# A wait moved on GpSimd: the second input after a silu burst is made only when both scans with decays in SBUF have ended

## The chip, the cores and the metric

The program runs on all 8 cores of one Trainium2 chip. Each core works on one of four images (two cores to an image, each stores one half of it), and the cores do not talk to each other. The metric is device time in microseconds (us) of the slowest core. Before: 593.24 us, the median of three runs (591.52 to 594.45).

## The reference, cut to what matters

Four layers follow each other, each with a group norm and a residual. The first is a Mamba block in four directions (rows, columns, diagonal, antidiagonal); the other three are attention. The change touches the first only. Its core is a linear recurrence over the 1024 tokens, for 192 channels and 16 states in each direction:

```
def step(s, inp):
    xt, dtt, bt, ct = inp
    dA = jnp.exp(dtt[:, :, None] * A)                       # decay
    s = s * dA + (dtt * xt)[:, :, None] * bt[:, None, :]    # input dBx
    return (s, jnp.einsum('bds,bs->bd', s, ct))
```

## The kernel before, in words

Two directions are done at a time (64 channels of each make 128 partitions), so there are 2 x 3 = 6 tiles of 128 partitions by 1024 tokens, and 16 states each: 96 steps, numbered g = 0 to 95. Every engine has its own program, written out by hand in the order of the steps, and semaphores join them. One step is:

- SyncE loads a row of B, spread over the partitions, into one of 3 buffers `brep` (two DMAs, line 341). It waits until GpSimd has made the input of step g-3, which used the same buffer.
- GpSimd makes the input dBx(g) = dtx * brep, 128x1024, into one of 4 buffers (line 905). It waits for `brep`, and until the scan of step g-4, which read the same buffer, has ended. Between some inputs it does other work (`beside`), four instructions of softplus for a coming tile among it (lines 878 to 889).
- ScalarE makes the decays as exp(dt * A) in two halves into a ring of 3 halves in PSUM, `dA` (line 703).
- VectorE scans: hst = dA * hst + dBx over 1024 tokens (line 1031, or in two halves on lines 1034 and 1038 where the ring of decays wraps). Then it multiplies the scan before by C, `crep`, which lies in PSUM (line 1007).
- TensorE spreads C over the partitions into `crep` (line 474) and adds the products up over the states in `acc` (line 488). After every 16 steps VectorE gates the tile (line 1012).

ScalarE has three silu bursts, at steps 9, 30 and 64 (`SILU_AT`): it loads a function table, does three silus and loads the table of exp again. So that VectorE has decays in that time, ScalarE makes the decays of the next two steps (`AHEAD`: 10, 11, 31, 32, 65, 66) ahead of the burst, whole, into two buffers `dAx` in SBUF (line 714). The scans of these six steps (line 1027) read both the decays and the input from SBUF; all other scans read the decays from PSUM.

In steady running GpSimd is ahead as far as its ring allows: dBx(g) begins as soon as scan g-4 has ended. "Burst two" below is the pair of scans 31 and 32, "burst three" the pair 65 and 66, "burst one" the pair 10 and 11.

Of the kernel before, what the change touches and what calls it, by code (L numbers as in the profile page):

```python
# [44 lines left out]
DA_RING, H_RING, B_RING, R_RING = 3, 4, 4, 3  # L45
# [17 lines left out]
OUT_AT = {49 + 2 * n + q: (n, q) for n in range(4) for q in range(2)}  # L63
SILU_AT = {9: "z0", 30: "x1", 64: "z1"}
AHEAD = [at + n for at in SILU_AT for n in (1, 2)]
HALVES = [(g, h) for g in range(STEPS) if g not in AHEAD for h in range(2)]
FIRST = {g: q for q, (g, h) in enumerate(HALVES) if h == 0}
STORE_AT, CHI_AT, CAST64_AT, CAST96_AT, SUB_AT = 44, 40, 42, 47, {43: 0, 48: 1}
# [41 lines left out]
def mamba(nc, d, kept):  # L110
    x1, ident, gdev, eps = kept.x1, kept.ident, kept.gdev, kept.eps
    with ExitStack() as ctx:
# [6 lines left out]
        def sem(name):  # L119
            return ctx.enter_context(nc.semaphore(name))  # L120
# [135 lines left out]
        scan_done = sem("m_scan_done")  # L256
# [33 lines left out]
        def place(g):  # L290
            i, s = divmod(g, NS)
            return i, s, i // TILES, i % TILES
# [10 lines left out]
        def _(sp):  # L303
# [34 lines left out]
            def load_b(g):  # L338
                _, s, t, _ = place(g)
                for q in range(2):  # L340
                    sp.dma_start(brep[LO * q:LO * q + LO, g % R_RING, :],
                                 d["bc"][t, q * NS + s].partition_broadcast(LO)).then_inc(brep_in[g % R_RING], 16)
# [24 lines left out]
        def _(pe):  # L367
# [96 lines left out]
            def replicate(g):  # L464

                _, s, t, _ = place(g)
                if s == 0:
                    pe.wait_ge(ccast_done, 2 * (t + 1))
                    pe.wait_ge(pick_done, 1)
                    pe.wait_ge(gat_done, 2)  # L470
                if g:
                    pe.wait_ge(hC_done, g)
                for h in range(2):
                    mm = pe.matmul(half(crep, h), pick[:, s, :, :].rearrange("p i m -> p (i m)"), half(cpart[:, t, :], h),  # L474
                                   start=True, stop=True)
                mm.then_inc(crep_mm, 1)
# [157 lines left out]
        def _(act):  # L634
# [58 lines left out]
            def decay(q):  # L693

                g, h = HALVES[q]
                i, s, t, j = place(g)
                if s == 0 and h == 0:
                    act.wait_ge(dt_done, i + 1)
                if q >= DA_RING:
                    act.wait_ge(scan_done, HALVES[q - DA_RING][0] + 1)  # L700
                else:
# [4 lines left out]
            def decay_ahead(g):  # L706

                i, s, t, j = place(g)
                n = AHEAD.index(g)
                if s == 0:  # L710
                    act.wait_ge(dt_done, i + 1)
                if n >= 2:
                    act.wait_ge(scan_done, AHEAD[n - 2] + 1)
                nc.scalar.activation(dAx[:, n % 2, :], dt[:, i % DT_RING, :], ACT.Exp,
                                     scale=aneg[:, t, j, s:s + 1]).then_inc(ahead_done, 1)

            def decays(g):

                if g in AHEAD:
                    return  # L720
                if g:
                    decay(FIRST[g] + 1)
                n = g + 1
                while n in AHEAD:
                    decay_ahead(n)
# [127 lines left out]
        @block.gpsimd  # L853
        def _(pool):
            pool.memset(seq[:, :, 0:PAD], 0.0).then_inc(pad_set, 1)
            pool.wait_ge(pad_set, 1)
            pool.memset(seq[C:CB, :, PAD:PAD + L], 1.0).then_inc(pad_set, 1)
            pool.wait_ge(pad_set, 2)
            pool.memset(cres[BC:2 * BC, :], 0.0).then_inc(pad_set, 1)
            pool.wait_ge(w_ld, 16 * 6)  # L860
            pool.wait_ge(pad_set, 3)
            pool.tensor_copy(pick[:, :, :, :].rearrange("p s i m -> p (s i) m"),
                             pickf[:, :, :].rearrange("p s i -> p (s i)").unsqueeze(2).broadcast_to([P, 2 * NS, LO])).then_inc(pick_done, 1)

            pool.wait_ge(idx_done, 1)
            pool.wait_ge(tok_out, 16)
            for way in range(2):
                for kt in range(KT):
                    pool.indirect_dma_start(gat[:, way, kt, :], None, d["tok"],  # L869
                                            bass.IndirectOffsetOnAxis(idx[:, way, kt:kt + 1], 0)).then_inc(gat_in[way], 16)  # L870

            def beside(g):
                for i, first in SPLUS.items():
                    base = 2 * i + 1
                    tile = dt[:, i % DT_RING, :]
                    if g == first + 7:
                        pool.wait_ge(exp_done, 2 * i + 1)
                        pool.tensor_tensor(r_sp, e_sp, r_sp, ALU.subtract).then_inc(rest_done, 1)
                    if g == first + 8:
                        pool.wait_ge(rest_done, base + 1)  # L880
                        pool.wait_ge(relu_done, 2 * i)
                        pool.tensor_tensor(r_sp, tile, r_sp, ALU.add).then_inc(rest_done, 1)
                    if g == first + 9:
                        pool.wait_ge(rest_done, base + 2)
                        pool.wait_ge(ln_done, i + 1)
                        pool.tensor_tensor(tile, e_sp, r_sp, ALU.add).then_inc(dt_done, 1)
                    if g == first + 10:
                        pool.wait_ge(dt_done, i + 1)
                        pool.tensor_tensor(dtx[:, i % DTX_RING, :], tile, xh[:, i % XH_RING, :], ALU.mult).then_inc(dtx_done, 1)
                if g in SUB_AT:  # L890
                    q = SUB_AT[g]
                    if q:
                        pool.wait_ge(ccast_done, 3)
                    else:
                        pool.wait_ge(chi_done, 2)
                    pool.tensor_tensor(cres[:, :], cres[:, :], cpart[:, 1, :], ALU.subtract).then_inc(csub_done, 1)

            for g in range(1, STEPS):
                i, s, _, _ = place(g)
                if s == 0 or g == 1:  # L900
                    pool.wait_ge(dtx_done, i + 1)
                pool.wait_ge(brep_in[g % R_RING], 32 * (g // R_RING + 1))
                if g >= B_RING:
                    pool.wait_ge(scan_done, g - B_RING + 1)
                pool.tensor_tensor(dBx[:, g % B_RING, :], dtx[:, i % DTX_RING, :], brep[:, g % R_RING, :], ALU.mult).then_inc(dBx_done, 1)  # L905
                beside(g)


            pool.wait_ge(feat_out, 16 * (KT // 2))
            for kt in range(KT):  # L910
                pool.indirect_dma_start(back[:, kt, :], None, d["feat"],  # L911
                                        bass.IndirectOffsetOnAxis(inv[:, kt:kt + 1], 0)).then_inc(back_in[kt // (KT // 2)], 16)

        @block.vector
        def _(dve):
# [98 lines left out]
            splits = 0  # L1014
            for g in range(STEPS):
                i, s, _, _ = place(g)
                if g:
                    dve.wait_ge(dBx_done, g)
# [4 lines left out]
                out, inp = hst[:, g % H_RING, :], dBx[:, g % B_RING, :]  # L1023
                if g in AHEAD:
                    n = AHEAD.index(g)
# [953 lines left out]
```

## Time and profile before

| | |
|---|---|
| median of three runs | 593.24 us (591.52 to 594.45) |
| profiled execution, its own time | 593.07 us |
| span of its slowest core (core 3) | 591.3 us |
| spans of all cores | 583.9 to 591.3 us |
| VectorE, GpSimd, ScalarE, TensorE busy | 77%, 55%, 50%, 86% of the span |

The span runs from the first to the last instruction of a core; 1.8 us of the time of that execution lie outside it. Starts are in us from the start of the span. A timeline row gives the start, the time that the row covers, engine, line, operation, output<-inputs, shape and the number of instructions; in brackets is the idle time ahead of it and who ended it. Neighbours on one engine can overlap by up to 0.1 us in these rows.

### The profile page before, as it was taken

The page shows a single profiled execution, that of the slowest core. Times are in us where ns is not written, and L with a number is a line of the kernel's source. Part 1 is how long each engine was busy: PE and PEld are TensorE (multiplying, and loading weights), DVE is VectorE, ACT ScalarE, POOL GpSimd, SP SyncE. Part 2 cuts the span into 40 slices and gives each one's busy share as a digit, 9 for nine tenths or more (in the row PEclk, how much of TensorE's full clock was granted, in tenths as well). Part 3 has the DMA queues.
Part 4 walks back from the last instruction along what each step waited for, and adds up shares of the span by engine and source line. Part 5 has one row for each costly group of instructions (what it writes and reads, how often), then busy time and mean ns, then how long its engine had stood idle before and what let it go on. Part 6 is the DMA issues. An engine that isn't in the chain of part 4 may idle for free. (4 is left out here: it accounts for less than half of the span.)

```text
span 591.3 us, 6988 instructions; the slowest of 8 cores (583.9 to 591.3 us)
## 1 busy us (share of the span) xinstructions
PE 505.8 (86%) x2426; PEld 267.5 (45%) x2426; DVE 454.6 (77%) x450; ACT 296.6 (50%) x565; POOL 325.1 (55%) x217
## 2 busy tenths in 40 slices
PE   4895696999997976799979776987999989999996
PEld 3432232323322322355323222542666786986794
DVE  1557799999999989899998999999834435553552
ACT  1558557356364483574576433443114524674274
POOL 3157699868975689889865987770330006000300
PEclk9897699999999999899978999999999998899888
DMA  8327855563574564745864377531115000000000
GB/s 200 81 59 133 191 150 152 145 177 90 157 189 136 136 148 110 177 112 147 182 162 106 93 188 182 144 104 37 40 39 199 1 1 1 3 1 1 3 1 14
DMA packets 22355, 61.99 MB, mean 105 GB/s; under 512 B 7184, under 2 KB 8016, under 8 KB 22064
## 3 DMA queue, kind: packets, MB, share of 16 engines
q1 hardware_dynamic: 21552, 60.36, 39.4%
q0 software_dynamic: 768, 1.18, 1.3%
q8 instruction: 19, 0.31, 0.2%
q14 instruction: 16, 0.13, 0.1%
HBM read 59.50 MB, written 1.25 MB: 103 GB/s over the span
## 5 line engine op out<-in xcount | busy, mean ns | idle before, releaser
L905 POOL TENSOR_TENSOR m_dBx<-m_dtx,m_brep 128x1024 f32<-128x1024 f32 x95 | 226.4, 2394 | 58.3 <-DMA m_brep<-bc 18.2
L488 PE MATMUL m_acc<-m_hst,ident 128*128 128x512 f32 x384 | 188.1, 614 | 1.6 <-DVE m_zs L1012 1.5
L703 ACT ACTIVATE m_dA<-m_dt,m_aneg 128x512 f32<-128x512 f32 x180 | 117.3, 682 | 133.7 <-DVE m_hst L1031 86.7
L1031 DVE TENSOR_TENSOR_SCAN m_hst<-m_dA,m_dBx 128x1024 f32<-128x1024 f32 x60 | 136.9, 2282 | 8.4 <-ACT m_dA L703 5.2
L1007 DVE TENSOR_TENSOR m_hst<-m_hst,m_crep 128x1024 f32<-128x1024 f32 x96 | 114.7, 1195 | 2.6 <-PE m_crep L474 2.6
L474 PE MATMUL m_crep<-m_cpart,m_pick 128*128 128x512 bf16 x192 | 60.1, 396 | 60.6 <-DVE m_hst L1007 55.4
L488 PEld LDWEIGHTS m_acc<-m_hst,ident 128*128 128x128 f32 x384 | 75.2, 197 | 67.1 <-issue 49.5
L1567 POOL COPY t_xw<-t_xnp 97x100 f32<-97x100 f32 (+2 forms) x66 | 15.5, 283 | 101.4 <-DVE t_xnp L1682 101.4
L474 PEld LDWEIGHTS m_crep<-m_cpart,m_pick 128*128 128x128 bf16 x192 | 11.9, 98 | 128.0 <-DVE m_hst L1007 98.4
L1038 DVE TENSOR_TENSOR_SCAN m_hst<-m_dA,m_hst,m_dBx 128x512 f32<-128x512 f32 x30 | 38.5, 1282 | 1.2 <-ACT m_dA L703 0.2
L1034 DVE TENSOR_TENSOR_SCAN m_hst<-m_dA,m_dBx 128x512 f32<-128x512 f32 x30 | 36.4, 1213 | 2.2 <-POOL m_dBx L905 2.2
L1620 ACT ACTIVATE t_pr<-t_sc,t_nmx 128x100 f32<-128x100 f32 (+3 forms) x78 | 28.8, 373 | 5.1 <-DVE t_nmx L1756 5.1
L869 POOL DMA_INDIRECT m_fe<-tok,m_idx x16 | 16.9, 1056 | 18.2 <-DMA tok<-m_dt 14.1
L407 PE MATMUL m_work<-m_seq,m_wconv 97*64 97x512 f32 x96 | 25.9, 618 | 0.0
L1027 DVE TENSOR_TENSOR_SCAN m_hst<-m_dAx,m_dBx 128x1024 f32<-128x1024 f32 x6 | 23.9, 3977 | 0.9 <-POOL m_dBx L905 0.9
L1347 PE MATMUL t_ps_t<-ident 128*128 128x128 f32 x140 | 23.0, 327 | 0.0
L1347 PEld LDWEIGHTS t_ps_t<-ident 128*128 128x128 f32 x140 | 20.9, 234 | 1.7 <-issue 1.5
L911 POOL DMA_INDIRECT m_tmp<-feat,m_inv x8 | 8.1, 1007 | 24.4 <-DMA feat<-m_fe 22.6
L1640 ACT COPY t_pT<-t_ps_t 100x512 f32<-100x512 f32 (+3 forms) x22 | 11.4, 519 | 18.3 <-PE t_ps_t L1500 18.2
L499 PEld LDWEIGHTS m_work<-m_wout,m_zs 128*128 128x128 f32 x84 | 14.5, 190 | 9.3 <-issue 7.4
L1488 PE MATMUL t_ps_t<-t_wqkv,t_xw 97*100 97x64 f32 (+2 forms) x156 | 17.8, 256 | 0.0
L499 PE MATMUL m_work<-m_wout,m_zs 128*128 128x192 f32 x84 | 16.5, 327 | 0.8 <-DVE m_zs L1051 0.8
(276 smaller groups left out, 722.5 us busy)
## 6 DMA issues: line engine op xcount, KB each, us to landing
m_brep<-bc SPq DMA_DIRECT2D x192, 256.0 KB, 4.3
t_table<-in_table SPq DMA_DIRECT2D x1, 1526.0 KB, 7.8
m_cw<-in_convw SPq DMA_DIRECT2D x2, 672.0 KB, 7.1
t_table<-in_table SPq DMA_DIRECT2D x1, 1045.5 KB, 10.1
m_cres<-m_bcs SPq DMA_DIRECT2D x6, 128.0 KB, 2.6
m_hst<-in_w_in SPq DMA_DIRECT2D x1, 672.0 KB, 5.8
m_wout<-in_wout SPq DMA_DIRECT2D x1, 576.0 KB, 10.4
m_brep<-in_inv_flip SPq DMA_DIRECT2D x1, 512.0 KB, 3.7
```

What stands on the lines that cost most here:

```text
L407: mm = pe.matmul(dst[LO * i:LO * i + LO], wconv[:, i, n, LO * j:LO * j + LO], seq[:, 2 * t + i, n + HALF * h:n + HALF * (h + 1)], start=n ...
L474: mm = pe.matmul(half(crep, h), pick[:, s, :, :].rearrange("p i m -> p (i m)"), half(cpart[:, t, :], h), start=True, stop=True)
L488: mm = pe.matmul(half(acc, h), ident[:, :], half(hst[:, g % H_RING, :], h), start=s == 0, stop=s == NS - 1)
L499: mm = pe.matmul(out[:, q * 2 * C:(q + 1) * 2 * C], y[:, j, bass.ts(2 * n + q, P)], wout[:, t, j, :], start=j == tiles[0], stop=j == tiles ...
L703: nc.scalar.activation(dA_half(q), half(dt[:, i % DT_RING, :], h), ACT.Exp, scale=aneg[:, t, j, s:s + 1]).then_inc(dA_done, 1)
L905: pool.tensor_tensor(dBx[:, g % B_RING, :], dtx[:, i % DTX_RING, :], brep[:, g % R_RING, :], ALU.mult).then_inc(dBx_done, 1)
L1007: dve.tensor_tensor(h, h, crep[:, :], ALU.mult).then_inc(hC_done, 1)
L1031: dve.tensor_tensor_scan(out, dA[:, a:a + L], inp, 0.0, ALU.mult, ALU.add).then_inc(scan_done, 1)
L1034: dve.tensor_tensor_scan(half(out, 0), dA_half(FIRST[g]), half(inp, 0), 0.0, ALU.mult, ALU.add).then_inc(scan_mid, 1)
L1038: dve.tensor_tensor_scan(half(out, 1), dA_half(FIRST[g] + 1), half(inp, 1), out[:, HALF - 1:HALF], ALU.mult, ALU.add).then_inc(scan_done, 1)
L1347: pe.matmul(bank[:, 0:P], ident[:, :], ident[:, :], start=True, stop=True)
L1620: e = nc.scalar.activation(pr[0:rows, n % DEEP, i * nk:(i + 1) * nk], sc[0:rows, n % DEEP, i * nk:(i + 1) * nk], ACT.Exp, bias=nmx[0:rows, ...
```

## The change

No instruction is added, removed or moved; the order on every engine is that of before. One semaphore value changes for two instructions. `HELD` is AHEAD[2] + 3 = 34 and AHEAD[4] + 3 = 68. The input of step 34 waited for 31 ended scans (the last of them scan 30) and waits for 33 (scan 32); the input of step 68 waited for scan 64 and waits for scan 66. In both cases those are the two scans with decays in SBUF. Burst one is left as it was.

```diff
+HELD = [AHEAD[n] + B_RING - 1 for n in (2, 4)]
...
-                if g >= B_RING:
+                if g in HELD:
+                    pool.wait_ge(scan_done, g - B_RING + 3)
+                elif g >= B_RING:
                     pool.wait_ge(scan_done, g - B_RING + 1)
                 pool.tensor_tensor(dBx[:, g % B_RING, :], dtx[:, i % DTX_RING, :], brep[:, g % R_RING, :], ALU.mult).then_inc(dBx_done, 1)
```

## Rows read from the trace of the kernel before

**Rows 1.** The page's costliest groups: VectorE's scans with decays in SBUF.

```profile
L1027 DVE TENSOR_TENSOR_SCAN m_hst<-m_dAx,m_dBx 128x1024 f32<-128x1024 f32 x6 | 23.9, 3977 | 0.9 <-POOL m_dBx L905 0.9
```

**Rows 2.** Busy PE, PEld, DVE, ACT, POOL over the 96 steps; clock, DMA share, GB/s.

```profile
60.00:420.00 360.00, 301.82 (x862) 120.68 (x862) 343.09 (x233) 183.71 (x263) 273.41 (x116) 0.96 0.54 140
```

**Rows 3.** Timeline of VectorE at burst two, core 3.

```profile
174.30 3.62 DVE L1027 TENSOR_TENSOR_SCAN m_hst<-m_dAx,m_dBx 128x1024 f32<-128x1024 f32 x1
...
178.95 3.60 DVE L1027 TENSOR_TENSOR_SCAN m_hst<-m_dAx,m_dBx 128x1024 f32<-128x1024 f32 x1
...
183.59 2.28 DVE L1031 TENSOR_TENSOR_SCAN m_hst<-m_dA,m_dBx 128x1024 f32<-128x1024 f32 x1
```

**Rows 4.** Timeline of GpSimd at burst two, core 3: inputs 33 to 35.

```profile
169.85 2.37 POOL L905 TENSOR_TENSOR m_dBx<-m_dtx,m_brep 128x1024 f32<-128x1024 f32 x1 [0.39 <-DVE m_hst L1031]
173.41 2.36 POOL L905 TENSOR_TENSOR m_dBx<-m_dtx,m_brep 128x1024 f32<-128x1024 f32 x1 [1.20 <-DVE m_hst L1038]
178.06 2.35 POOL L905 TENSOR_TENSOR m_dBx<-m_dtx,m_brep 128x1024 f32<-128x1024 f32 x1 [2.29 <-DVE m_hst L1027]
```

**Rows 5.** Timeline of VectorE at burst three and behind it, core 3.

```profile
299.61 4.17 DVE L1027 TENSOR_TENSOR_SCAN m_hst<-m_dAx,m_dBx 128x1024 f32<-128x1024 f32 x1
...
305.94 2.48 DVE L1027 TENSOR_TENSOR_SCAN m_hst<-m_dAx,m_dBx 128x1024 f32<-128x1024 f32 x1
...
312.93 1.22 DVE L1007 TENSOR_TENSOR m_hst<-m_hst,m_crep 128x1024 f32<-128x1024 f32 x1 [0.95 <-PE m_crep L474]
...
317.20 1.22 DVE L1007 TENSOR_TENSOR m_hst<-m_hst,m_crep 128x1024 f32<-128x1024 f32 x1 [0.85 <-PE m_crep L474]
```

**Rows 6.** Timeline of GpSimd at burst three, core 3: inputs 67 to 69.

```profile
296.95 4.68 POOL L905 TENSOR_TENSOR m_dBx<-m_dtx,m_brep 128x1024 f32<-128x1024 f32 x2 [0.95 <-DMA m_brep<-bc]
303.92 2.36 POOL L905 TENSOR_TENSOR m_dBx<-m_dtx,m_brep 128x1024 f32<-128x1024 f32 x1 [2.29 <-DVE m_hst L1027]
```

**Rows 7.** Timeline at burst one, core 3: scan 10, and GpSimd's inputs around it.

```profile
95.37 6.74 DVE L1027 TENSOR_TENSOR_SCAN m_hst<-m_dAx,m_dBx 128x1024 f32<-128x1024 f32 x1 [0.88 <-POOL m_dBx L905]
...
92.99 6.98 POOL L905 TENSOR_TENSOR m_dBx<-m_dtx,m_brep 128x1024 f32<-128x1024 f32 x3
100.78 12.41 POOL L905 TENSOR_TENSOR m_dBx<-m_dtx,m_brep 128x1024 f32<-128x1024 f32 x4 [0.82 <-DMA m_brep<-bc]
```

**Rows 8.** Line 1027 alone at bursts two, three, core 7: DVE busy, clock, DMA.

```profile
170.00:190.00 20.00, 7.22 (x2) 1.00 0.57 153
295.00:315.00 20.00, 6.09 (x2) 0.91 0.51 137
```

**Rows 9.** Timeline of ScalarE behind the silus of burst two, core 3.

```profile
179.49 1.30 ACT L703 ACTIVATE m_dA<-m_dt,m_aneg 128x512 f32<-128x512 f32 x2
```

**Rows 10.** TensorE at burst three, core 3: timeline row; window (columns of rows 2).

```profile
304.95 1.03 PE L474 MATMUL m_crep<-m_cpart,m_pick 128*128 128x512 bf16 x2 [2.80 <-DVE m_hst L1007]
...
305.00:310.00 5.00, 4.90 (x7) 1.46 (x8) 5.00 (x4) 1.07 (x2) 2.71 (x2) 0.50 0.45 114
```

**Rows 11.** Spans and mean granted clock of two cores.

```profile
core 3: 591.3 us, clock 0.954
...
core 7: 589.5 us, clock 0.956
```

**Rows 12.** Timeline of GpSimd behind burst three, core 0, and of VectorE at scan 76.

```profile
301.46 2.36 POOL L905 TENSOR_TENSOR m_dBx<-m_dtx,m_brep 128x1024 f32<-128x1024 f32 x1 [2.29 <-DVE m_hst L1027]
...
312.85 2.35 POOL L878 TENSOR_TENSOR m_tmp<-m_tmp 128x1024 f32<-128x1024 f32 x1 [2.14 <-ACT m_tmp L816]
...
329.02 6.99 POOL L905 TENSOR_TENSOR m_dBx<-m_dtx,m_brep 128x1024 f32<-128x1024 f32 x3
...
332.90 1.21 DVE L1034 TENSOR_TENSOR_SCAN m_hst<-m_dA,m_dBx 128x512 f32<-128x512 f32 x1
```

**Rows 13.** Time from issue to landing of the `brep` loads, core 0, 296 to 325 us.

```profile
DMA to landing us min/median/max: 3.4/4.0/4.8
```

**Rows 14.** The same of 255 to 295 us.

```profile
DMA to landing us min/median/max: 3.4/4.5/6.5
```

## The prediction, made before the run

> **What bounds the kernel now.** I read the page first, for the costly groups, then the busy time by stage, then the timelines of VectorE and GpSimd side by side at the three bursts, and last ScalarE, TensorE and the loads there, to see who would be late next. In the stretch of the 96 steps VectorE is busy 343.09 of 360 us, GpSimd 273.41, TensorE 301.82 [rows 2]: VectorE sets the pace, and a microsecond taken out of one of its instructions there comes off the end, so long as no other engine becomes late. The six scans with decays in SBUF take 3977 ns in the mean [rows 1], against 2.28 us for the same shape with decays in PSUM [rows 3]. They are the ones that the change is about.
>
> Their lengths follow GpSimd. At burst two, input 34 runs from 173.41 to 175.77 and scan 31 from 174.30: 1.47 us in common, and the scan takes 3.62. Input 35 runs from 178.06 to 180.41 and scan 32 from 178.95: 1.46 in common, 3.60 long [rows 3, 4]. At burst three inputs 67 and 68 end at 301.63 and scan 65 begins at 299.61: 2.02 in common, 4.17 long; input 69 ends at 306.28 and scan 66 begins at 305.94: 0.34 in common, 2.48 long [rows 5, 6]. At burst one GpSimd is busy until 99.97 and scan 10 begins at 95.37: 4.60 in common, 6.74 long [rows 7]. Length less common time is 2.15, 2.14, 2.15, 2.14 and 2.14 us. So while GpSimd works, such a scan stands still, and GpSimd does not: its inputs take 2.35 to 2.37 [rows 4]. Where GpSimd comes second it is the one that waits: four inputs at burst one take 12.41 us, 3.10 each [rows 7].
>
> **The change, part by part.** Input 34 (68) now begins when scan 32 (66) has ended, so nothing of GpSimd lies beside the four scans of bursts two and three, if inputs 33 and 67 are done by then. Input 33 is done at 172.22 and scan 31 begins at 174.30; input 67 is done at 299.30 (half of its row) and scan 65 begins at 299.61 [rows 3 to 6].
>
> The price of an undisturbed scan is in no row. From below it is the 2.14 that the five subtractions give; from above the least disturbed one, 2.48 [rows 5]. I take 2.145, since five cases with 0.34 to 4.60 us in common agree within 0.01. On core 3 the four scans take 3.62 + 3.60 + 4.17 + 2.48 = 13.87 us and would take 8.58: 5.29 less. On core 7 they take 7.22 + 6.09 = 13.31 [rows 8]: 4.73 less. The other cores look like core 7 or lie between. With 2.48 for each the gains would be 3.95 and 3.4; with the 2.28 us of a scan with decays in PSUM, the nearest of other kinds, 4.75 and 4.2.
>
> The Trainium skill (SBUF — State Buffer, section Who interferes with whom) says that a VectorE instruction with two SBUF inputs and a GpSimd instruction that reads SBUF exclude each other, that whoever comes first keeps the port for its whole length, and that the other stops fully rather than slowing. By that rule a scan's own length is its length less the common time, and the sum is 5.29 and 4.73; if the two engines shared a port's bandwidth instead, the subtraction would tell nothing and the sum could go by the 2.28. The traces bear the rule out in both directions.
>
> What the wait delays. Behind input 34 on GpSimd stand inputs 35 and on; behind it on SyncE stand the loads, since the load for step 37 waits for input 34. I put the new times on core 3's clock. From the end of one scan to the start of the next, with the product with C between them, go 1.03 us; with a gate as well 2.16 [rows 3, 5]. So scan 31 runs from 174.30 to 176.44, scan 32 from 177.5 to 179.6, and scan 33 from 180.65 (before: 183.59). Input 34 runs from 179.75 to 182.1, 35 to 184.5, 36 to 186.8. The load for 37 is issued at 182.1. With 4.8 us, the longest landing behind burst three [rows 13], since there are two DMAs to issue, its data are there at 186.9 and input 37 is done at 189.3. VectorE needs 34 at 185.1 (scan 33 and 2.16 later) and 37 three steps, 10 us, after that. GpSimd needs 2.35 us for a step and VectorE 2.28 + 1.03 = 3.31, so it is as far ahead as before by about step 40. Cost: nothing; the cover is the three inputs that the ring holds.
>
> ScalarE's burst is the next thing to be late at burst two. The second half of the decays of step 33 is the first of the two at 179.49, done at 180.14 [rows 9], and scan 33 would begin at 180.65: 0.5 us to spare, so nothing again. If this cover were gone, each 0.1 us that ScalarE is late would cost 0.1.
>
> A second gain on core 3. While VectorE stood still TensorE had nothing to do for 2.80 us, and after it the granted clock was 0.50, which is 1.2 GHz [rows 10]; two products with C then waited for TensorE, 0.95 and 0.85 us [rows 5]. With scan 65 at 2.14 us that idle time shrinks by 2.03, to 0.8. That the clock then stays up is my choice; I expect full clock and these 1.80 us back. Core 7 has no such waits.
>
> The sum. Core 3 [rows 11]: 591.3 - 5.29 - 1.80 = 584.2. Core 7: 589.5 - 4.73 = 584.8, now the slowest of the eight. So the gain of the slowest core lies between 4.73, which every core has, and 591.3 - 584.8 = 6.5, all of what core 3 can give before core 7 sets the time. The lower end would be true where the slowest core of a run had lost nothing to its clock. I take the middle, 5.6. The profiled execution took 593.07 us, 0.17 under the median; 593.24 - 5.6 = 587.6 us.
>
> **The rivals.** A difference under 0.5% (3.0 us) is about what a measurement of this kernel cannot tell from none.
>
> *GpSimd is late at the softplus of burst three, and part of the gain turns into a wait for its inputs.* On core 0 the four softplus instructions and inputs 73 to 78 run without a gap from 312.85; input 76 ends at 331.35 and scan 76 begins at 332.90 [rows 12]: 1.5 us to spare. In the new kernel (VectorE 1.8 earlier there) input 68 begins at 299.65 where, in step with VectorE, input 70 began at 301.46. Input 71 must await a load issued at 302.0. With 4.8 us for it, inputs 71 and 72 follow each other from 306.8 to 311.5, and the softplus, which in step would begin at 311.05, begins 0.45 late. That fits into the 1.5. With the landing of 6.5 that an earlier stretch shows [rows 14], it would begin 2.15 late and scan 76 would wait 0.65. For: GpSimd has no idle time there to catch up. Against: landings are short just behind the burst. Its time is 593.24 - 4.73 + 0.65 = 589.2. Chance 0.12.
>
> *Slower: the same lateness, grown.* To cost more than the change brings, and 3.0 besides, GpSimd would have to be 1.5 + 4.7 + 3.0 = 9.2 us late at input 76, a load of 4.8 + 9.2 - 0.45 = 13.5 us against at most 6.5. Its time is 596.5 or more. Chance 0.04.
>
> *The first input is late and does the harm instead.* Input 67 is not held, and on core 3 it ended only 0.31 us ahead of scan 65; GpSimd there waited for its load just before [rows 6]. By the exclusion in rows 7 each microsecond of input 67 beside the scan costs VectorE one, at most 2.36. The skill's rule, that the first comer keeps the port, says the same. For: that margin. Against: the scan is not moved against the loads, which follow the same steps. 593.24 - 4.73 + 2.0 = 590.5. Chance 0.05.
>
> *The change does nothing*, the scans being slow for what they read. The 3.6 us is the same on most cores, which speaks for it; scan 66 at 2.48 us, of the same shape and operands, speaks against it strongly. 593.2. Chance 0.03.
>
> *TensorE becomes the bound or its clock falls after all*: two waits as on core 3 stay, or arise on the slowest core, 0.95 + 0.85, and 593.24 - 4.73 + 1.0 to 1.8 gives 590. Chance 0.08.
>
> **How the numbers follow.** My forecast holds 0.68, and 587.6 is its time, with 585.6 (all of 7.1 and a little) to 589.8 (undisturbed scans at 2.48) as its own range. With the first rival and the TensorE one the range for 8 in 10 goes from 585.5 to 590.5. Faster by over 0.5% means below 590.3: the forecast, and most of these two, 0.82. Within 0.5%: the rest of them, the late input 67 and no effect, 0.14. Slower: 0.04.
>
> **What the next profile would show.** Right: four scans of line 1027 at 2.1 to 2.2 us in bursts two and three, and two of burst one as long as before; GpSimd idle for some 7 us ahead of inputs 34 and 68, released by line 1027; no wait of VectorE for line 905 behind the bursts; the granted clock of core 3 full at burst three. Wrong: scans that stay near 3.6 (then GpSimd was not the cause); a wait of VectorE for line 905 near scan 76, or for line 703 at scan 33; or all as forecast in the steps and the time back in the attention layers, which the change does not touch and whose clock differs from core to core.

## The result, and the profile after

The changed kernel takes 589.1 us, against 593.15 for the kernel before (medians of 20 runs each, taken together). Four of the changed kernel's runs fell into a slower state of the chip, so all ratios and the medians from here on are of fast runs alone, in which its median is 588.06 us. The ratio is 0.991 with a 95% interval of 0.9882 to 0.9939: 5.3 us faster, with an interval of 3.6 to 7.0. Predicted were 587.6 us and a gain of 5.6. The profiled execution took 591.17 us; its slowest core is core 0, with a span of 589.4.

The scans with decays in SBUF (line 1030 now), on core 0: duration as least, median and greatest (in ns), and who waited for them.

```profile
L1030 DVE TENSOR_TENSOR_SCAN m_hst<-m_dAx,m_dBx x6: 2281/2284/4439, 98.4 to 301.7; 128x1024 f32<-128x1024 f32 x6
...
  POOL m_dBx L908: 16.5, 2
```

Four of the six take 2.28 us, and GpSimd waits twice for them, 16.5 us in all. In the timeline of VectorE at burst two, where [rows 3] stood at 3.62 and 3.60:

```profile
175.09 2.29 DVE L1030 TENSOR_TENSOR_SCAN m_hst<-m_dAx,m_dBx 128x1024 f32<-128x1024 f32 x1
...
178.40 2.28 DVE L1030 TENSOR_TENSOR_SCAN m_hst<-m_dAx,m_dBx 128x1024 f32<-128x1024 f32 x1
...
181.72 2.28 DVE L1034 TENSOR_TENSOR_SCAN m_hst<-m_dA,m_dBx 128x1024 f32<-128x1024 f32 x1
```

and GpSimd beside it, where [rows 4] had an input beside each scan. Input 34 now begins when scan 32 has ended, after an idle time of 7.82 us, and inputs 34 to 37 follow without a gap:

```profile
170.64 2.37 POOL L908 TENSOR_TENSOR m_dBx<-m_dtx,m_brep 128x1024 f32<-128x1024 f32 x1 [0.53 <-DVE m_hst L1034]
180.83 9.33 POOL L908 TENSOR_TENSOR m_dBx<-m_dtx,m_brep 128x1024 f32<-128x1024 f32 x4 [7.82 <-DVE m_hst L1030]
```

To see where the time came from on every core, and not on the slowest alone, I took the starts of the 96 scans from VectorE's timelines (the profiled executions before and after, 8 cores each) and subtracted:

| from the start of scan | before, us | after, us | difference |
|---|---|---|---|
| 31 to 40 | 34.10 to 34.12 | 31.44 to 31.45 | -2.66 or -2.67 on all eight |
| 40 to 65 | 90.23 to 91.21 | 90.24 to 91.13 | -0.95 to +0.89, in the mean -0.15 |
| 65 to 80 | 53.58 to 53.60 on six cores, 54.04, 56.22 (core 3) | 52.07 or 52.08 on seven, 52.37 | -1.5 on five, -1.23, -1.97, and -4.15 on core 3 |
| 80 to 95 | 52.05 to 52.07 | 52.05 to 52.08 | none |

So every core gains 2.66 at burst two, and at burst three 1.52 as a rule: 4.18 us, of which only core 6 gives some back (its 65 to 80 took 52.37 us, see below). The interval of 3.6 to 7.0 us holds these 4.2 and the 5.6 predicted alike. The stretch from scan 0 to 31 is not touched and differs by up to 5.8 us between the two executions, either way, and the attention layers by up to 5.5: that is why two single profiles cannot be compared by their spans.

Behind burst three GpSimd and VectorE on core 0 stand like this (GpSimd's inputs 68 to 70, its softplus, inputs 76 to 79; then VectorE's scan 76), to be read against [rows 12]:

```profile
304.10 6.98 POOL L908 TENSOR_TENSOR m_dBx<-m_dtx,m_brep 128x1024 f32<-128x1024 f32 x3 [8.70 <-DVE m_hst L1030]
...
316.17 2.36 POOL L879 TENSOR_TENSOR m_tmp<-m_tmp 128x1024 f32<-128x1024 f32 x1
...
332.35 9.30 POOL L908 TENSOR_TENSOR m_dBx<-m_dtx,m_brep 128x1024 f32<-128x1024 f32 x4
...
335.54 1.22 DVE L1037 TENSOR_TENSOR_SCAN m_hst<-m_dA,m_dBx 128x512 f32<-128x512 f32 x1
```

Input 76 is done at 334.7 (332.35 and 2.33), and scan 76 begins at 335.54: 0.9 us to spare where it was 1.5. The softplus begins 18.95 us after scan 65 (297.22) where it was 19.80 (312.85 less 293.05); in step with VectorE it would be 18.28. It is 0.67 late on this core, and hidden.

On core 6 it is not. There inputs 71 and 72 waited 0.74 and 0.77 us for their loads, the softplus began 20.04 us after scan 65 (294.16), which is 1.76 late, and scan 76 had 1.5 to spare:

```profile
314.20 2.35 POOL L879 TENSOR_TENSOR m_tmp<-m_tmp 128x1024 f32<-128x1024 f32 x1
...
332.77 1.22 DVE L1037 TENSOR_TENSOR_SCAN m_hst<-m_dA,m_dBx 128x512 f32<-128x512 f32 x1 [0.22 <-POOL m_dBx L908]
```

VectorE waited 0.22 us for input 76, as the first rival of the prediction has it.

### The profile page after: what moved, and what is told of

Its sections match the earlier page's. It is cut to its first block and busy times, and to the rows that moved or that the text cites. A ratio compares the mean times of both kernels' runs of the same rounds, so it can differ in the third digit from the quotient of the medians.

```text
span 589.4 us, 6972 instructions; the slowest of 8 cores (578.1 to 589.4 us)
## 1 busy us (share of the span) xinstructions
PE 504.0 (86%) x2410; PEld 269.5 (46%) x2426; DVE 449.2 (76%) x450; ACT 296.7 (50%) x565; POOL 325.8 (55%) x217
## 5 line engine op out<-in xcount | busy, mean ns | idle before, releaser
L908 POOL TENSOR_TENSOR m_dBx<-m_dtx,m_brep 128x1024 f32<-128x1024 f32 x95 | 227.0, 2402 | 54.3 <-DVE m_hst L1030 16.5
L489 PE MATMUL m_acc<-m_hst,ident 128*128 128x512 f32 x384 | 185.5, 607 | 2.0 <-DVE m_zs L1015 2.0
L475 PE MATMUL m_crep<-m_cpart,m_pick 128*128 128x512 bf16 x176 | 56.1, 394 | 60.4 <-DVE m_hst L1010 51.1
L1350 PE MATMUL t_ps_t<-ident 128*128 128x128 f32 x140 | 20.3, 299 | 0.0
L1491 PE MATMUL t_ps_t<-t_wqkv,t_xw 97*100 97x64 f32 (+2 forms) x156 | 19.6, 271 | 0.0
L1491 PEld LDWEIGHTS t_ps_t<-t_wqkv,t_xw 97*100 97x100 f32 (+2 forms) x156 | 18.7, 191 | 0.3 <-issue 0.2
L1350 PEld LDWEIGHTS t_ps_t<-ident 128*128 128x128 f32 x140 | 18.2, 208 | 1.3 <-issue 1.0
L1526 PE MATMUL t_ps_s<-t_pT,t_vk 100*32 100x64 f32 (+8 forms) x300 | 16.0, 232 | 1.6 <-ACT t_pT L1643 1.6
```

The costliest lines, as they stand in the source:

```text
L489: mm = pe.matmul(half(acc, h), ident[:, :], half(hst[:, g % H_RING, :], h), start=s == 0, stop=s == NS - 1)
L1350: pe.matmul(bank[:, 0:P], ident[:, :], ident[:, :], start=True, stop=True)
L1491: mm = pe.matmul(v_bank[0:nk, i * 2 * HP:(i + 1) * 2 * HP], xw[:, first:first + nk], wqkv[0:C + 1, layer, col:col + 2 * HP], start=True, s ...
L1526: mm = pe.matmul(img[:, first:first + step * (len(rr) - 1) + 1:step, c0:c0 + step * (n_cols - 1) + 1:step], vk[0:nk, n % DEEP, i * 2 * HP ...
```

## The experiments

Theory A: a scan with both operands in SBUF stands still while GpSimd reads SBUF, and what GpSimd then makes later is hidden by the ring (the inputs that lie ready in the 4 buffers). Rivals B are named run by run. The stage times below are worked out from scan starts as above, over eight cores.

**Burst two alone.**

```diff
-HELD = [AHEAD[n] + B_RING - 1 for n in (2, 4)]
+HELD = [AHEAD[n] + B_RING - 1 for n in (2,)]
```

> Only burst two is held (input 34); burst three as before. Theory A (a scan with both operands in SBUF stands still while GpSimd works on SBUF; undisturbed it takes 2.28 us; what GpSimd then makes later is hidden): scans 31 and 32 at 2.28 us each and 65 and 66 at about 3.6 and 2.5; from the start of scan 31 to that of scan 40 31.45 us on every core, as with the whole change, against 34.11 before; from scan 65 to scan 80 53.6 as before. The time falls by about 2.7 us, to 590.5. Rival B (part of the gain comes from the loads and inputs falling differently later on): the stretch from 40 to 65 or from 65 to 80 changes by a microsecond or more on all cores.

Measured: 31 to 40 31.44 or 31.45 us on seven cores; 65 to 80 53.6 on five, the others 53.17 to 54.71; 40 to 65 90.3 to 90.8 on seven and 93.1 on one, so no shift on all cores, as rival B wanted it. The ratio to the kernel before is 0.9962 (0.9934 to 0.999), -2.3 us. The hold at burst two is worth what its stage shows, by itself. On core 3 31 to 40 took 31.67: scan 31 was 2.51 us long, as its first input was late (see below).

**Waiting for one scan of the two.**

```diff
-                    pool.wait_ge(scan_done, g - B_RING + 3)
+                    pool.wait_ge(scan_done, g - B_RING + 2)
```

> Inputs 34 and 68 wait for the first of the two scans (31, 65) and not for the second. Theory A: scan 31 at 2.28 us, but then inputs 34 and 35 are both free to go, run back to back for 4.7 us and scan 32 stands still through both: about 5.9 us. The two together 8.2 against 7.22 before, so from scan 31 to scan 40 about 35.1 us, worse than before (34.11); burst three likewise about 7.1 against 6.09, from scan 65 to 80 about 54.6. The time is 2 us over the kernel before. Rival B (each held scan gains by itself, half the wait is half the gain): scan 32 at 3.6, 32.8 us from 31 to 40, 52.1 to 53.3 from 65 to 80, and 590 to 591 in all.

Measured: 32.77 to 32.79 us and 52.28 or 52.29, ratio 0.9966 (0.9933 to 0.9999). The rival's numbers for the stages are right, and mine, that this would be worse than before, are wrong. VectorE and GpSimd on core 3:

```profile
173.83 2.28 DVE L1030 TENSOR_TENSOR_SCAN m_hst<-m_dAx,m_dBx 128x1024 f32<-128x1024 f32 x1
...
177.15 3.62 DVE L1030 TENSOR_TENSOR_SCAN m_hst<-m_dAx,m_dBx 128x1024 f32<-128x1024 f32 x1
```

```profile
176.26 11.28 POOL L908 TENSOR_TENSOR m_dBx<-m_dtx,m_brep 128x1024 f32<-128x1024 f32 x4 [4.50 <-DVE m_hst L1030]
```

Input 34 began 0.89 us ahead of scan 32, which then took 1.34 more than 2.28. But the scan went on when that one input ended, and it was input 35 that waited: four inputs took 11.28 us where four undisturbed ones take 9.33 (above). So it is one instruction of GpSimd that holds a scan up here, not all that are ready behind it. At burst one scan 10 was held up by two inputs (4.6 us in common [rows 7]; the second of them began some 2.3 us behind the scan), and once by three (a scan 10 of 9.05 us on one core of the next kernel). Why the turn changes hands at the first end here and later there, these runs do not tell.

**GpSimd writes beside the scans, and reads nothing.** Six memsets ahead of inputs 34 and 68; `extra` only orders them.

```diff
                 if g in HELD:
+                    pool.wait_ge(scan_done, g - B_RING + 1)
+                    for n in range(6):
+                        pool.memset(dBx[:, g % B_RING, :], 0.0).then_inc(extra, 1)
+                        pool.wait_ge(extra, 6 * HELD.index(g) + n + 1)
                     pool.wait_ge(scan_done, g - B_RING + 3)
```

> The changed kernel, with six memsets of 128x1024 added on GpSimd ahead of inputs 34 and 68, into the buffer of that input, while scans 31, 32 (65, 66) run; they write SBUF and read nothing. In the start-up of the program a memset of 32x1024 took 0.94 us, so six cover about 6 us. Theory A1 (only GpSimd's reads of SBUF hold up such a scan): the four scans stay at 2.28 us, 31.45 us from scan 31 to 40 and 52.1 from 65 to 80, perhaps 0.5 more where input 34 comes later. Theory A2 (any GpSimd instruction on SBUF holds it up): scans 31 and 65 take 4 us or more, and 31 to 40 takes 33 or more.

Measured: 31.44 or 31.45 us on all cores; 52.07 or 52.08 on six, 53.04 and 54.21 on two; ratio 0.9933 (0.9899 to 0.9968). Core 0, VectorE and then GpSimd:

```profile
169.84 2.29 DVE L1035 TENSOR_TENSOR_SCAN m_hst<-m_dAx,m_dBx 128x1024 f32<-128x1024 f32 x1
173.16 2.29 DVE L1035 TENSOR_TENSOR_SCAN m_hst<-m_dAx,m_dBx 128x1024 f32<-128x1024 f32 x1
```

```profile
168.94 6.01 POOL L908 MEMSET m_dBx<- 128x1024 f32 x6 [1.16 <-DVE m_hst L1046]
```

GpSimd was busy from 168.94 to 174.95, over the whole of one scan and most of the other, and neither was longer. On the two cores with a longer stage scan 65 took 2.39 and 3.06 us, but not for the memsets: input 67, a product, still ran for its first 0.24 and 0.90 us. Scan 76 waited 0.78 and 0.82 us for its input there besides. So a busy GpSimd is not the cause, nor is its writing. What the product does and the memset does not is to read SBUF; an instruction that reads one tensor instead of two was not run.

**GpSimd reads early, and the hold stays.** The same place, with two more products of input 34 (68) instead of the memsets.

```diff
+                    for n in range(2):
+                        pool.tensor_tensor(dBx[:, g % B_RING, :], dtx[:, i % DTX_RING, :], brep[:, g % R_RING, :], ALU.mult).then_inc(extra, 1)
+                        pool.wait_ge(extra, 2 * HELD.index(g) + n + 1)
```

> The changed kernel, with the product of input 34 (68) made twice more on GpSimd as soon as scan 30 (64) has ended, into the same buffer, ahead of the held one: the reading and writing of before beside the scans, and the hold as well. Theory A: the scans are held up again, scan 31 by both (about 6 us) or scans 31 and 32 by one each (3.6 and 3.6); from scan 31 to 40 34.1 to 35.2 us, from 65 to 80 53.6 to 55.9. Rival B (the gain is from the later order of inputs and loads, not from the idle GpSimd): scans at 2.3 and 31.5 us as in the changed kernel, since input 34 itself is made at the same time.

Measured: 33.76 to 34.35 us, and 53.39 to 57.21; ratio 0.9991 (0.9958 to 1.0024). At burst two input 34 itself still waits for scan 32, as in the changed kernel, and most of the gain is gone. The scans there are 3.62 and 3.27 us on six cores: one product beside each, the second of which had to wait for scan 31 (core 0):

```profile
172.55 6.65 POOL L908 TENSOR_TENSOR m_dBx<-m_dtx,m_brep 128x1024 f32<-128x1024 f32 x2 [1.19 <-DVE m_hst L1046]
```

The two scans are 2.3 us longer than in the changed kernel, and so is the stretch from 31 to 40. So it is the idle GpSimd that brings the time, not the later order of inputs and loads. Burst three does not show it as clearly, since the added work makes others late there: on core 3 scans 65 and 66 took 2.29 and 2.28 us, and 65 to 80 still 54.42, with waits of 1.33 us for decays and 0.80 for an input; on core 6, with 57.21, VectorE waited 2.96 us at once for TensorE. The ratio holds all of this.

**One scan longer.** This prices the cover.

```diff
-                    pool.wait_ge(scan_done, g - B_RING + 3)
+                    pool.wait_ge(scan_done, g - B_RING + 4)
```

> The wait of inputs 34 and 68 made one scan longer: until scan 33 (67) has ended. It tells how much the ring of inputs still hides. Theory A (the cover is the inputs that the ring holds; behind it VectorE waits, and at burst three the softplus of GpSimd has about 1 us to spare): at burst two the product and the gate take 2.2 us against 2.5 until input 34 is there, so scan 34 waits 0.3 us and 31 to 40 takes 31.8; at burst three scan 68 waits 1.5 us for its input and scan 76 perhaps 0.8 more, 65 to 80 takes 53.5 to 54.4. The time 2 us over the changed kernel. Rival B (GpSimd has no slack at all behind a burst: the lateness stays and grows): 33 us or more from 31 to 40 and 55 or more from 65 to 80.

Measured: 31.82 or 31.83 us, and 54.75 to 56.21; ratio 1.0007 (0.9974 to 1.0039). VectorE on core 0, its waits for inputs:

```profile
184.73 2.29 DVE L1034 TENSOR_TENSOR_SCAN m_hst<-m_dA,m_dBx 128x1024 f32<-128x1024 f32 x1 [0.29 <-POOL m_dBx L908]
...
311.73 2.29 DVE L1034 TENSOR_TENSOR_SCAN m_hst<-m_dA,m_dBx 128x1024 f32<-128x1024 f32 x1 [1.43 <-POOL m_dBx L908]
...
340.39 1.22 DVE L1037 TENSOR_TENSOR_SCAN m_hst<-m_dA,m_dBx 128x512 f32<-128x512 f32 x1 [0.83 <-POOL m_dBx L908]
```

The three waits came where they were expected and in the sizes expected (scans 34, 68 and 76). Burst three cost 2.7 to 4.1 against the changed kernel where I expected 1.5 to 2.3: on core 0 a product waited 0.57 us for TensorE besides, on core 3 scan 72 waited 1.64 us for its decays. On four cores it took the 55 or more that rival B wanted, though its 33 or more at burst two did not come, and the lateness did not grow on: 80 to 95 took 52.05 to 52.08 as before. From 40 to 65 it took 91.0 to 94.6 us (90.2 to 91.1 after the change), which I had not expected; as single cores of other kernels also reach 92 to 94 there, how much of it the longer wait made is not shown. I expected 2 us over the changed kernel; the whole gain is gone.

**Holds at burst one.** The changed kernel again, and three kernels that add to it: input 13 held like the others; inputs 11 and 12 held, each until the scan before it has ended; input 12 alone.

```diff
+HELD = [AHEAD[n] + B_RING - 1 for n in (0, 2, 4)]
```

```diff
+                if g in AHEAD[1:2] or g == AHEAD[1] + 1:
+                    pool.wait_ge(scan_done, g)
```

```diff
+                if g == AHEAD[1] + 1:
+                    pool.wait_ge(scan_done, g)
```

> The changed kernel once more, as the base for the next three, which add a hold at burst one to it. Theory A: 31.45 us from scan 31 to 40 and 52.1 from 65 to 80 on nearly every core; from scan 10 to 31 75 to 80 us by core, as in the kernel before, since burst one is not held. The time 4 to 6 us under the kernel before.

> The same rule at burst one too: input 13 also waits until scans 10 and 11 have ended. Theory A (GpSimd is late there, and inputs 11 and 12 do most of the harm; the hold of 13 spares scan 11 alone): scan 10 stays at 2.9 to 6.7 us by core, scan 11 goes from 3.26 to 2.28; from scan 10 to 31 about 1.0 us less where scan 10 is the same (78.9 becomes 77.9 where it takes 6.74). The time 1 us under the changed kernel, less than the runs can tell. Rival B (GpSimd has no time to give where it is late): VectorE waits for an input behind the burst, and 10 to 31 grows.

> The changed kernel, and at burst one input 11 waits for scan 10 and input 12 for scan 11. Theory A: both scans take 2.28 us, but VectorE waits for inputs 11 and 12, which take 2.4 us each behind the scan against 1.0 for the product: scan 12 begins about 9.6 us after scan 10, against 12.1 where scan 10 took 6.74 and 8.3 where it took 2.96. From scan 10 to 31 about 76.4 on the late cores (78.9 before) and up to 76.4 on the early ones (75.2). The time 1 to 2.5 us under the changed kernel, if the slowest core is a late one. Rival B (what counts is when GpSimd has made the inputs up to 16, since it is late until then): 10 to 31 stays at 78.9 or grows on the late cores.

> The changed kernel, and at burst one input 12 alone waits for scan 11. Theory A: scan 10 is held up by input 11 only, at most 4.5 us long; scan 11 takes 2.28; scan 12 then waits for input 12 and begins at most 10.3 us after scan 10 (12.1 where it took 6.74 before). From scan 10 to 31 at most 77.2 on the late cores, 75 on the early ones. Rival B as for the hold of 11 and 12: no less than 78.9 on the late cores.

| kernel | scan 10, us | scan 10 to 31, us | median, us | ratio to before (95%) |
|---|---|---|---|---|
| changed, again | 4.43 to 6.75 | 76.6 to 79.0 | 587.67 | 0.9919 (0.9891 to 0.9947) |
| and input 13 | 2.95 to 6.75 | 75.2 to 78.9 | 587.12 | 0.9937 (0.9914 to 0.9959) |
| and inputs 11, 12 | 2.28 or 2.29 | 76.5 on seven, 77.0 | 587.97 | 0.9927 (0.9908 to 0.9947) |
| and input 12 | 2.95 to 4.18 | 75.7 to 77.3 | 586.52 | 0.991 (0.9878 to 0.9941) |

The kernel before, run with them, took 592.36. For inputs 11 and 12 the stretch from 10 to 31 came as forecast (76.4), and for 12 nearly so (77.3 at most for 77.2, and 75.7 for 75 on the earliest core): about 2 us off the late cores, with waits of VectorE in place of the stalls. The early cores lose by it, 76.5 where they take 75.2 without the hold. For 13 the expected microsecond was missing on two late cores, one of which waited 0.94 us for TensorE instead. In the times none of the three can be told from the changed kernel. Another loss shows on core 7 of the kernel with inputs 11 and 12 held, in the rows of scan 31 and of inputs 32 and 33:

```profile
174.55 3.83 DVE L1032 TENSOR_TENSOR_SCAN m_hst<-m_dAx,m_dBx 128x1024 f32<-128x1024 f32 x1
```

```profile
171.54 4.69 POOL L910 TENSOR_TENSOR m_dBx<-m_dtx,m_brep 128x1024 f32<-128x1024 f32 x2 [1.91 <-issue]
```

Input 33 ended at 176.23, 1.68 us into scan 31, which is 1.55 longer for it. The first input is not held, and a late one does what the second did.

## Why the prediction was right, and where its sizes were off

The time fell, by about as much as forecast and for the cause named, but one term of the sum was too large, another stays open, and one cover did not hold on every core.

**The cause**, that such a scan stands still while GpSimd works, was right, and narrower than I put it: reads do it, and writes do not. The Trainium skill (SBUF — State Buffer, section Who interferes with whom) says that a VectorE instruction with two SBUF inputs contends with a GpSimd instruction that reads SBUF, not with one that only writes; the memsets here agree, with scans of 2.29 us beside 6.01 us of them. The prediction also took from the Trainium skill that the first comer keeps the port, and saw that borne out in both directions. Scan 32 of the kernel that waits for one scan fits, and scan 10 on core 3 does not: it stood still for an input that began some 2.3 us behind it [rows 7].

**The price of an undisturbed scan** was the mis-sized term: I took 2.145 us from five subtractions and it is 2.284, the 2.28 of the scan with decays in PSUM, which I had named as the nearest row and set aside. With it the common gain is 4.2, as I had worked out, and as measured (4.18), not 4.73. The five agreed because they share one error: 3.62 less 2.284 is a stall of 1.336 where the rows have 1.47 in common, 4.17 gives 1.886 for 2.02, and 2.48 gives 0.196 for 0.34. Each time 0.13 or 0.14 us, as if a row of GpSimd ended that much after it had let go of the scan; the rows do not show why.

**The slowest core's extra** is the term that stays open: 0.9 us over the common gain, from what core 3 had lost to its clock. That part came true on core 3, whose stage from 65 to 80 fell by 4.15. TensorE's idle time at burst three is 0.91 us there, where I had said 0.8, and the clock, 0.50 in [rows 10], is full at the same steps, with 1.00 in the windows from 295 to 305:

```profile
295.50 0.61 PE L475 MATMUL m_crep<-m_cpart,m_pick 128*128 128x512 bf16 x2 [0.91 <-DVE m_hst L1010]
```

```profile
300.00:305.00 5.00, 4.81 (x13) 1.98 (x14) 4.96 (x4) 3.09 (x6) 5.00 (x3) 1.00 0.50 112
```

But another core was the slowest in the profiled execution of the changed kernel. Core 0 began scan 95 at 401.38, where core 3 began it at 396.19, and took 188.02 us from there to its end, the longest of the eight. Its clock in the attention layers (busy PE, PEld, DVE, ACT, POOL, clock, DMA) does not set it apart:

```profile
420.00:589.00 169.00, 157.25 (x1368) 124.83 (x1365) 75.06 (x164) 79.26 (x254) 21.70 (x73) 0.92 0.07 23
```

It is 0.92 on core 3 too, whose span is 582.6. So which core is the slowest differs between executions, and a loss that one core had once is not sure to be the slowest core's. Whether the slowest core gains more than the common 4.2 stays open: 593.15 less 4.2 is 588.95, the forecast was 587.6, and the median of 588.06 lies between. In the repeat of the two kernels the mean span of the eight cores fell by 6.0 us (586.25 to 580.27), more than the stages account for, and the traces do not show where. With the common gain 0.55 too large and the extra open, there is some luck in how near the forecast came.

**The covers** held, but for one core. ScalarE's second half for step 33 was the first of two begun at 180.28, so done at 180.93, and scan 33 began at 181.72: 0.8 to spare where I had 0.5, the scans being longer by 0.28 together.

```profile
180.28 1.30 ACT L704 ACTIVATE m_dA<-m_dt,m_aneg 128x512 f32<-128x512 f32 x2
```

The softplus was 0.67 late on core 0 instead of 0.45 and cost nothing there. On core 6 it was 1.76 late, and the wait of 0.22 us at scan 76 is the sign of being wrong that the prediction named. No core of the kernel before has that wait; in the five other kernels with both holds and the wait for two scans, five of 40 cores have it, 0.31 to 0.82 us. So this rival came true, on few cores and for little. The cover at burst three is thin, as the kernel with one scan more shows.

**The rivals.** The late first input is real and not common: the profiles of the changed kernel and of its repeat have no such scan, with burst two alone held one core had one of 2.51 us there, and the four kernels that add to the change have nine among their 64 scans 31 and 65, of 2.39 to 3.83 us. The core with the longest, shown above for the kernel with inputs 11 and 12 held, lost 1.98 us from 31 to 40. No effect, a lasting lateness of GpSimd and a bound by TensorE did not come.

## What to carry to other kernels

When an instruction's time varies between equal shapes, lay the other engines' rows over it before looking at its own work; if it grows by what they have in common, the cheapest cure may be to let the other engine idle, so long as a ring still covers it. Price the undisturbed instruction by the nearest undisturbed row, not by a subtraction that uses the end of another engine's row. Let each core's stages, not the slowest core's span, tell a gain below 1%.

## What the runs showed of the hardware

A scan with both operands in SBUF takes 2.28 us when left alone, the same as with one of them in PSUM. Memsets of GpSimd do not disturb it (2.29 us); its products of two SBUF tensors stop it whole, for what is left of one of them (3.62 us) or for two or three (6.74 and 9.05), and they are themselves stopped by a scan that is under way (four took 11.28 us, with one scan among them, where four undisturbed ones take 9.33).
